# Two attention entries: target partitions of the spread reads, one read per nested tensor, and stores from two queues

**Profiler page.** One profiled execution on the slowest core, in us unless ns is written; L12 is line 12 of the kernel. 1 busy time (PEld: TensorE's weight loads), 2 busy tenths in 40 slices (PEclk: granted clock), 3 DMA queues, 4 the chain that ended last, 5 costly groups with the idle time before them and its releaser, 6 DMA issues.

```text
span 3341.8 us, 91251 instructions
## 1 busy us (share of the span) xinstructions
PE 2744.1 (82%) x39796; PEld 1438.6 (43%) x39796; DVE 1828.4 (55%) x3413; ACT 1426.8 (43%) x3099; POOL 648.7 (19%) x700
## 2 busy tenths in 40 slices
PE   3478888898877978889887889878888798887987
PEld 1365324742256412664136632365324652256412
DVE  4445565465654656537655457555665466654354
ACT  1234454435444354344624437343454435444252
POOL 0131221211121211212203121121221212122210
PEclk8699888998799987999979998899988998799997
DMA  3211222012220123201331022211222012320111
GB/s 101 59 22 49 46 59 54 15 48 48 65 49 12 48 48 66 54 5 57 59 68 35 22 67 52 60 22 49 43 61 54 15 49 47 65 46 12 57 32 32
DMA packets 227742, 154.72 MB, mean 46 GB/s; under 512 B 179976, under 2 KB 206856, under 8 KB 220432
## 3 DMA queue, kind: packets, MB, share of 16 engines
q1 hardware_dynamic: 222736, 136.29, 17.4%
q10 hardware_dynamic: 4608, 12.59, 2.3%
HBM read 107.85 MB, written 41.21 MB: 45 GB/s over the span
## 4 chain that ended last, share of the span: by engine, by line
PE 65%; DVE 17%; DMA 6%; issue 6%; ACT 3%; SPq 3%; ACTq 1%; POOL 0%; DVEq 0%
PE bank L974 7%; PE bank L683 5%; PE bank L1036 4%; PE bank L962 4%; PE bank L911 4%; PE bank L575 3%; PE bank L702 3%; PE bank L902 3%; PE bank L903 3%; PE bank L639 3%; DMA arenaA<-heads_scratch 3%; PE bank L1015 3%; PE bank L1050 2%; PE bank L698 2%; PE bank L669 2%
## 5 line engine op out<-in xcount | busy, mean ns | idle before, releaser
L1291 ACT ACTIVATE arenaB<-bank,arenaB 128x512 f32<-128x512 f32 x512 | 346.9, 685 | 202.1 <-DVE arenaB L1709 195.8
L1709 DVE TENSOR_REDUCE arenaB<-bank 128x2 f32<-128x1024 f32 x256 | 311.5, 1222 | 219.2 <-PE bank L962 219.2
L1495 DVE TENSOR_TENSOR arenaB<-bank,W 128x256 f32<-128x256 f32 x384 | 159.6, 422 | 339.0 <-PE bank L683 333.6
L683 PE MATMUL bank<-arenaB 64*64 64x64 f32 x6144 | 246.6, 232 | 69.9 <-DVE arenaA L1539 51.1
L1440 DVE SCALAR_TENSOR_TENSOR arenaA<-bank,W,arenaA 128x511 f32<-128x511 f32 (+2 forms) x384 | 286.3, 747 | 22.9 <-ACT arenaA L1131 4.8
L974 PE MATMUL bank<-arenaB 128*1 128x512 f32 x1024 | 274.3, 630 | 22.3 <-DVE arenaB L1714 22.3
L702 PE MATMUL bank<-arenaB 64*64 64x64 f32 x6144 | 247.9, 232 | 33.4 <-issue 17.2
L575 PE MATMUL bank<-W 128*128 128x512 f32 x548 | 275.1, 641 | 0.0
L1896 POOL TENSOR_TENSOR arenaB<-arenaB,arenaA 128x512 f32<-128x512 f32 x120 | 152.1, 1273 | 622.5 <-DMA arenaA<-comb_scratch 377.7
L1144 ACT ACTIVATE arenaB<-bank 128x256 f32<-128x256 f32 x384 | 146.8, 385 | 272.1 <-PE bank L702 223.4
L683 PEld LDWEIGHTS bank<-arenaB 64*64 64x64 f32 x6144 | 219.9, 146 | 94.4 <-DVE arenaA L1539 58.9
(11 more groups left out here) (234 smaller groups left out, 5137.5 us busy)
## 6 DMA issues: line engine op xcount, KB each, us to landing
arenaA<-comb_scratch SPq DMA_DIRECT2D x24, 1280.0 KB, 9.1
l_scratch<-arenaB SPq DMA_DIRECT2D x32, 512.0 KB, 2.7
heads_scratch<-arenaB SPq DMA_DIRECT2D x96, 128.0 KB, 1.8
arenaB<-gamma_scratch SPq DMA_DIRECT2D x16, 640.0 KB, 7.9
arenaB<-eg_scratch SPq DMA_DIRECT2D x32, 256.0 KB, 10.4
A<-l_scratch SPq DMA_DIRECT2D x512, 4.0 KB, 1.7
arenaB<-x_scratch SPq DMA_DIRECT2D x512, 4.0 KB
arenaA<-eg_scratch SPq DMA_DIRECT2D x16, 512.0 KB, 7.4
```

The costliest lines, as they stand in the source:

```text
L683: mm = pe.matmul(cell(bank, res_half(e, g), q), L[c][s, q, :], T[s, q, :], start=True, stop=True)
L1291: ex = sc.activation(Ering[i % 8], ps[PAIR_BANK[p % 3] + t][:, :], ACT.Exp, bias=mcol[:, i % 8:i % 8 + 1], scale=-1.0, accum_out=zcol[:, i ...
L1495: ve.tensor_tensor(Wm[:, 4 * g:4 * g + 4, :], group(bank, g).rearrange("a (q t) -> a q t", q=4), mask, ALU.mult).then_inc(w_ev.sem, 1)
L1709: ve.tensor_reduce(mcol[:, 2 * (p % 4):2 * (p % 4) + 2], both(bank), AX, ALU.min).then_inc(a_m.sem, 1)
```

**Timings so far.**

| | before |
|---|---|
| median of 3 runs | 3339.5 us (3334.59 to 3339.61) |
| profiled execution, its time | 3343.62 us |
| its span | 3341.8 us |
| granted TensorE clock, mean | 0.898 |
| PE busy | 2744.1 us (82%) |
| DVE busy | 1828.4 us (55%) |
| ACT busy | 1426.8 us (43%) |
| POOL busy | 648.7 us (19%) |
| DMA | 154.72 MB, mean 46 GB/s |

**Reference program.**

```python
def _L1_attn_ref(X_embed, Wq, bq, Wk, bk, Wv, bv, Wo, bo):
    ...
    Q = X_embed @ Wq + bq
    K = X_embed @ Wk + bk
    V = X_embed @ Wv + bv
    Q = Q.reshape(N, heads, L, dh)
    ...
    scale = np.float32(1.0 / np.sqrt(H))
    Q = Q * scale
    K = K * scale
    scores = jnp.einsum('neax,nebx->neab', Q, K)
    A = jax.nn.softmax(scores, axis=2)
    Out = jnp.einsum('neab,neax->neax', A, V)
    ...

def _L1_ffn_ref(x, router_prob, ...):
    ...
    q = q.reshape(b, t, h, dh).transpose(0, 2, 1, 3)
    k = k.reshape(b, t, h, dh).transpose(0, 2, 1, 3)
    ...
    attn = jnp.einsum('bhqd,bhkd->bhqk', q, k) * scale
    attn = jax.nn.softmax(attn, axis=-1)
    ...
```

**Modification.** In the first attention the third group of 16 rows is read to partitions 64-79 in place of 32-47. GpSimd fills partitions 32-63 with zeros in every batch, after its last product of the experts; its copies and the score matmuls take 80 rows in place of 48. In the nested attention each part is stored once for each of its places (12 stores of 128 KB a batch in place of 6), so that one read of 96 rows per tensor takes the place of six reads of 16 rows; it waits for all three parts. In both attentions SyncE keeps the stores of part 0 of k, part 0 of q and part 1 of k; ScalarE issues part 1 of q and the two last parts, behind its casts.

```diff
@@ signals
-        b_wr = [Signal(f"b_part{i}_stored", 16) for i in range(6)]
+        b_wr = [Signal(f"b_part{i}_stored", 16 * (3 - i % 3)) for i in range(6)]
+        x_zero = Signal("attn_zero_rows", 1)
...
-        b_dma = Signal("b_spread", 12 * 16)
+        b_dma = Signal("b_spread", 2 * 16)
...
-        def attn_stores(sp, b):
-
-            for part in range(3):
-                for t in (1, 0):
-                    if part < 2:
-                        sp.wait_ge(a_cast.sem, a_cast.at(b, 2 * part + 2 - t))
-                    else:
-                        sp.wait_ge(a_dve.sem, a_dve.at(b, 6 - t))
-                    for i in range(6):
-                        if (Q_PARTS, K_PARTS)[t][i] == part:
-                            sp.dma_start(head_d[t, 128 * i:128 * i + 128, :], (qsp, ksp)[t][part]).then_inc(a_wr[3 * t + part].sem, 16)
...
-                    sp.dma_start(part_d[3 * t + part, :, :], (qsp, ksp)[t][part]).then_inc(b_wr[3 * t + part].sem, 16)
+        def attn_store(eng, b, t, part):
+
+            if part < 2:
+                eng.wait_ge(a_cast.sem, a_cast.at(b, 2 * part + 2 - t))
+            else:
+                eng.wait_ge(a_dve.sem, a_dve.at(b, 6 - t))
+            for i in range(6):
+                if (Q_PARTS, K_PARTS)[t][i] == part:
+                    eng.dma_start(head_d[t, 128 * i:128 * i + 128, :], (qsp, ksp)[t][part]).then_inc(a_wr[3 * t + part].sem, 16)
+
+        def nested_store(eng, b, t, part):
...
+            for i in range(6):
+                if (Q_PARTS, K_PARTS)[t][i] == part:
+                    eng.dma_start(nest_d[t, 128 * i:128 * i + 128, :], (qsp, ksp)[t][part]).then_inc(b_wr[3 * t + part].sem, 16)
@@ attn_reads
-                    eng.dma_start(rows_in[16 * g:16 * g + 16, :].rearrange("x (b a z) -> x b a z", b=2, a=2)[:, :, a, :],
+                    x0 = (0, 16, 64)[g]
+                    eng.dma_start(rows_in[x0:x0 + 16, :].rearrange("x (b a z) -> x b a z", b=2, a=2)[:, :, a, :],
@@ nested_reads
             for part in range(3):
-                eng.wait_ge(b_wr[3 * t + part].sem, b_wr[3 * t + part].at(b, 16))
-                for i in range(6):
-                    if order[i] == part:
-                        eng.dma_start(rows_in[16 * i:16 * i + 16, :],
-                                      part_d[3 * t + part, :, :].rearrange("(x g) t -> x (g t)", g=8)
-                                      ).then_inc(b_dma.sem, 16)
+                stored = b_wr[3 * t + part]
+                eng.wait_ge(stored.sem, stored.at(b, stored.per))
+            eng.dma_start((QHrow, KHrow)[t][0:96, :], nest_d[t, :, :].rearrange("(x g) z -> x (g z)", g=8)).then_inc(b_dma.sem, 16)
@@ SyncE (the nested stores likewise)
-                attn_stores(sp, b)
+                attn_store(sp, b, 1, 0)
+                attn_store(sp, b, 0, 0)
+                attn_store(sp, b, 1, 1)
                 attn_reads(sp, b, 0)
@@ TensorE
                 keep_warm(12)
+                pe.wait_ge(x_zero.sem, x_zero.at(b, 1))
                 pe.wait_ge(a_in[0].sem, a_in[0].at(b, 96))
...
-                                       KXe[u][0:48, 512 * (i % 4) + 128 * k:512 * (i % 4) + 128 * k + 128],
-                                       QX[0:48, :, 32 * g:32 * g + 32], start=True, stop=True)
+                                       KXe[u][0:80, 512 * (i % 4) + 128 * k:512 * (i % 4) + 128 * k + 128],
+                                       QX[0:80, :, 32 * g:32 * g + 32], start=True, stop=True)
@@ ScalarE (the nested stores likewise)
                 casts(b, a_dve, a_cast)
+                attn_store(sc, b, 0, 1)
+                attn_store(sc, b, 1, 2)
+                attn_store(sc, b, 0, 2)
                 sc.wait_ge(a_mm.sem, a_mm.at(b, 3))
@@ GpSimd
+                po.wait_ge(f_pool.sem, f_pool.at(b, NE - 2))
+                po.memset(A[32:64, 8192:16384], 0.0).then_inc(x_zero.sem, 1)
+                po.wait_ge(x_zero.sem, x_zero.at(b, 1))
                 po.wait_ge(a_in[1].sem, a_in[1].at(b, 96))
...
-                    po.tensor_copy(KXe[g // 4 % 2][0:48, 512 * (g % 4):512 * (g % 4) + 512].rearrange("a (e t) -> a e t", e=16),
-                                   KX[0:48, :, 32 * g:32 * g + 32]).then_inc(a_kx.sem, 1)
+                    po.tensor_copy(KXe[g // 4 % 2][0:80, 512 * (g % 4):512 * (g % 4) + 512].rearrange("a (e t) -> a e t", e=16),
+                                   KX[0:80, :, 32 * g:32 * g + 32]).then_inc(a_kx.sem, 1)
```

More of the change, by code:

```diff
@@ L257, in build @@
         head_d = nc.dram_tensor("heads_scratch", [2, 6 * 128, S], BF16, kind="Internal").ap()
-        part_d = nc.dram_tensor("parts_scratch", [6, 128, S], BF16, kind="Internal").ap()
+        nest_d = nc.dram_tensor("nested_scratch", [2, 6 * 128, S], BF16, kind="Internal").ap()
         max_d = nc.dram_tensor("max_scratch", [32, 128], BF16, kind="Internal").ap()
@@ L340, in build @@
         block = ctx.enter_context(nc.Block())
-        def attn_stores(sp, b):
-            for part in range(3):
-                for t in (1, 0):
-                    if part < 2:
-                        sp.wait_ge(a_cast.sem, a_cast.at(b, 2 * part + 2 - t))
-                    else:
-                        sp.wait_ge(a_dve.sem, a_dve.at(b, 6 - t))
-                    for i in range(6):
-                        if (Q_PARTS, K_PARTS)[t][i] == part:
-                            sp.dma_start(head_d[t, 128 * i:128 * i + 128, :], (qsp, ksp)[t][part]).then_inc(a_wr[3 * t + part].sem, 16)
[L354 to L361, removed]
-                    sp.dma_start(part_d[3 * t + part, :, :], (qsp, ksp)[t][part]).then_inc(b_wr[3 * t + part].sem, 16)
+        def attn_store(eng, b, t, part):
[7 more added lines that the diff above has]
+        def nested_store(eng, b, t, part):
+            if part < 2:
+                eng.wait_ge(b_cast.sem, b_cast.at(b, 2 * part + 2 - t))
+            else:
+                eng.wait_ge(b_dve.sem, b_dve.at(b, 6 - t))
+            for i in range(6):
+                if (Q_PARTS, K_PARTS)[t][i] == part:
+                    eng.dma_start(nest_d[t, 128 * i:128 * i + 128, :], (qsp, ksp)[t][part]).then_inc(b_wr[3 * t + part].sem, 16)
         def attn_reads(eng, b, t):
@@ L377, in nested_reads @@
         def nested_reads(eng, b, t):
-            order, rows_in = ((Q_PARTS, QHrow), (K_PARTS, KHrow))[t]
             for part in range(3):
-                eng.wait_ge(b_wr[3 * t + part].sem, b_wr[3 * t + part].at(b, 16))
-                for i in range(6):
-                    if order[i] == part:
-                        eng.dma_start(rows_in[16 * i:16 * i + 16, :],
-                                      part_d[3 * t + part, :, :].rearrange("(x g) t -> x (g t)", g=8)
-                                      ).then_inc(b_dma.sem, 16)
+                stored = b_wr[3 * t + part]
+                eng.wait_ge(stored.sem, stored.at(b, stored.per))
+            eng.dma_start((QHrow, KHrow)[t][0:96, :], nest_d[t, :, :].rearrange("(x g) z -> x (g z)", g=8)).then_inc(b_dma.sem, 16)
         @block.sync
@@ L522, in sequence @@
                     later_decays(b + 1)
-                nested_stores(sp, b)
+                nested_store(sp, b, 1, 0)
+                nested_store(sp, b, 0, 0)
+                nested_store(sp, b, 1, 1)
                 nested_reads(sp, b, 0)
@@ L1006, in _ @@
                     pe.wait_ge(l_ok.sem, l_ok.at(b * NC + NC + 3, 1))
-                pe.wait_ge(b_dma.sem, b_dma.at(b, 12 * 16))
+                pe.wait_ge(b_dma.sem, b_dma.at(b, 2 * 16))
                 pe.wait_ge(b_dve.sem, b_dve.at(b, 6))
@@ L1300, in _ @@
                 casts(b, b_dve, b_cast)
+                nested_store(sc, b, 0, 1)
+                nested_store(sc, b, 1, 2)
+                nested_store(sc, b, 0, 2)
                 nested_reads(sc, b, 1)
```

**Forecast.** TensorE was taken to wait on the first attention's DMA reads, limited by their target partitions. 40 us there plus 12 us nested made 52 us, giving 3288 us, 3258 to 3314 in 8 of 10 cases.

**After the run.** New time over old: 1.0075, so slower.

| | before | after |
|---|---|---|
| median of 11 runs each, side by side | 3332.08 us | 3357.72 us |
| ratio, 95% interval | | 1.0075 (1.0055 to 1.0094): slower |
| span of the profiled execution | 3341.8 us | 3355.1 us |
| DMA | 154.72 MB | 161.01 MB |

The account below looks back on a forecast made before the run.

Parts of the forecast that it names:

- The 40 us: First attention's reads: third group moved, drain 6.3 us instead of 12.3, net 5 us a batch, times eight.
- 1 us a batch: First attention: stores moved from SyncE cost 0.45 us each on ScalarE ahead of its key reads, about 1 us lost.
- hidden: Zero fill on GpSimd: about 7 us, costing nothing because GpSimd otherwise waits 33 us a batch for the reads.
- The nested part: Nested attention: one read over 96 partitions despite doubled store bytes, gaining 1.5 us a batch, 12 us in all.
- stream the same 512 columns: First attention's score matmuls: 80 rows instead of 48 stream the same number of columns; no cost was counted.
- The rival: DMA engines or HBM bound the drain: first attention gains nothing, nested costs 2 us a batch, 3356 us; slower given 0.04.

**Why the prediction was wrong.**

Forecast was 3288 us, faster by 52: 40 from a quicker drain of the first attention's reads, 12 from the nested attention. Measured was a ratio of 1.0075, slower by 25 us. The 40 us did not come, and two costs that the sum had at 1 us a batch and at nothing took 26 and 22 us.

**The main cause of the loss: a small store in the tail of the k reads.** The prediction let the handed-over stores cost 1 us a batch on ScalarE and took the earlier end of SyncE's queue as free. It was not. Behind its q reads SyncE issues the gate stores, three stores of the next batch's gate values: two of 32 KB and one of 128 single floats (`gl_scratch`). Issues before and after in the first batch (start us, us):

```profile
376.45 5.73 SPq L352 DMA_DIRECT2D heads_scratch<-arenaB  x12
381.70 4.40 ACTq L373 DMA_DIRECT2D arenaA<-heads_scratch  x6
382.30 4.58 SPq L373 DMA_DIRECT2D arenaA<-heads_scratch  x6
386.93 1.04 SPq L416 DMA_DIRECT2D gamma_by_half<-u  x1
388.01 0.43 SPq L417 DMA_DIRECT2D gl_scratch<-u  x1
```

```profile
375.07 4.01 SPq L351 DMA_DIRECT2D heads_scratch<-arenaB  x8
378.17 1.92 ACTq L351 DMA_DIRECT2D heads_scratch<-arenaB  x4
379.55 4.40 SPq L373 DMA_DIRECT2D arenaA<-heads_scratch  x6
381.21 1.67 ACTq L373 DMA_DIRECT2D arenaA<-heads_scratch  x2
382.98 2.58 ACTq L373 DMA_DIRECT2D arenaA<-heads_scratch  x4
384.00 0.57 SPq L412 DMA_DIRECT2D gamma_by_half<-u  x1
384.62 0.43 SPq L413 DMA_DIRECT2D gl_scratch<-u  x1
```

Before, SyncE issued the next batch's gate stores after ScalarE's last k read (386.10 us); after, they go out before it (384.62 against 385.56), since SyncE has four stores less and ScalarE four more. The data of these stores follow the q reads on SyncE's queue: the last q packet ended at 395.5 us before and at 390.8 after, the last k packet at 394.5 and 394.1. So the 128 single floats now move beside the last k reads, where before they moved after them. The completions of these reads, on which GpSimd's copies and so TensorE wait, come at 399.07 us though the data stopped flowing at 394. It happens in all seven batches that have a next one, about 5 us each (24.6 to 26.2 us from first store to first score matmul); the eighth, without gate stores, takes 20.5. With that one store held until k was in place, and the rest as in the change but for what SyncE issues behind it, this stretch fell from 197.6 to 166.0 us over the eight batches, and the ratio to the kernel before from 1.0075 to 0.9993: 0.82%, 27 us, more than the whole loss. What SyncE issues behind it, four copies of 8 KB, is not to blame: the kernel before had the same late completion in two of its eight batches (25.4 and 24.7 us), there of the q reads, and issued these copies only after the reads had landed. Why those two batches were hit, and how 512 bytes hold up the completions of other transfers, no run here shows.

**The zero fill was not hidden.** "Hidden" was argued from GpSimd's idle time alone; the fill's size was right (about 7 us, measured 6.92). It starts while VectorE and TensorE finish the experts, and one VectorE operation, for the next batch's gates, between the update of x and the layer norm, lasts until the fill ends: 3.04 us in place of 0.18. In the first batch (start us, us):

```profile
357.86 6.92 POOL L1905 MEMSET arenaA<- 32x8192 f32 x1
361.80 3.03 DVE L1408 TENSOR_SCALAR u<-u 128x64 f32<-128x64 f32 x1
```

The layer norm comes later, TensorE stands idle in it for 2.85 us, and from 368.41 us on its granted clock is at the lower of its two levels for 6.8 us: a mean of 0.76 from the update of x to the first store, in place of 1.00 (windows of the first batch, before and after; PE busy, granted clock, DMA share, GB/s):

```profile
366.20:376.40 10.20, 8.77 (x31) 1.00 0.01 2
```

```profile
361.10:375.10 14.00, 10.37 (x29) 0.76 0.01 2
```

That is 22 us over the batches (103.5 against 81.5). With all three gate stores held until k was in place the ratio to the kernel before was 0.9989; with the fill moved behind VectorE's splits as well, the stretch was 81.5 us again and the ratio 0.9888. So the change without these two costs is 1.1% faster than the kernel before, though its reads drain no quicker. The Trainium skill, page "SBUF — State Buffer", section "Who interferes with whom", says that VectorE and GpSimd share one pair of SBUF ports, held for a whole instruction, and that a tensor_scalar in a two-port mode waits for it; the trace agrees (the operation ends with the fill), and operations of other kinds under the same fill, such as the update of x at 0.75 us, kept their length.

**The drain of the first attention's reads: the step that was to bring 40 us brought nothing.** The prediction took the target partitions, 0 to 47, for the limit of these reads, and the rate of the stores, 250 GB/s, for what they would reach without it: 6.3 us a batch in place of 12.3. With the third group on partitions 64-79 the 1.57 MB still took 12.6 us, 125 GB/s, against 12.5 in the kernel before; with the rows put back to 32-47 in the changed kernel, 12.7. The place gains nothing. Each read still reaches only 16 partitions, wherever they lie. In the kernel before with reads of 48 partitions, they drained at 155 GB/s, 10.2 us a batch. The Trainium skill, page "SBUF — State Buffer", section "Can I just issue two DMAs to hit both halves?", says that two transfers to different halves run hardly faster than one; the traces agree, and the prediction had used that page's map of ports without this part of it. What limits the wider read was not settled.

**The nested part came out in size.** Put at 12 us, it measured 14.6 us less from first nested store to first nested score matmul, and 0.9972 of the time (9 us) when tried alone. The 12 us had been read from the score matmuls' waits for issue and for the parts, 19.0 us; of those only 5.9 went, so part of the agreement is luck. DMA traffic of the kernel before, then after, 470-490 us in slices of 0.5 us:

```profile
GB/s 0 0 0 0 0 53 209 0 78 205 504 131 133 86 217 283 232 275 217 318 256 115 131 131 148 115 115 131 148 131 164 98 156 82 221 401 246 57 0 33
```

```profile
GB/s 0 0 0 0 0 0 0 0 260 262 264 262 262 295 336 350 334 338 199 0 49 197 147 377 328 246 213 311 262 229 295 164 229 303 401 336 107 33 0 1
```

The twelve reads of 16 rows, 1.57 MB, take 11.5 us a batch (137 GB/s) there too; the two reads of 96 rows 6.9 us (230 GB/s; the last slices of both lines hold another store as well), which more than pays for twice the stores.

**80 rows were not neutral.** They "stream the same 512 columns", but the first attention's score loop took 486.9 us in place of 498.1 with them, and with 48 rows put back and no fill 503.9. This hid part of the loss.

**The rival's number came by luck.** The prediction's way to the other side, 3356 us, lies 2 us from the measured median. It had the reads right in that they gained nothing, but took its loss from the doubled nested stores, which gained; the measured loss came from the small store and from the fill.

**What to carry to other kernels.**

A queue that is relieved issues its next transfers earlier: look up what those are, and whether a store of many single values then falls beside a read that something waits for. GpSimd's idle time does not make an operation on it free: look at what VectorE does in the same microseconds. And try to widen a single transfer before spreading narrow ones over other partitions: moving a 16-row read elsewhere gave nothing, one read over 96 rows 1.7 times the rate.

**What the runs showed of the hardware that was not expected.**

The granted clock in the first attention's score loop went with the number of rows. In the four kernels with 80 rows (32 of them zeros) all 32 loops took 60.2 to 61.8 us; in the four with 48 rows the 32 loops took 60.5 to 65.9. Windows over one loop each, before, with 48 rows put back into the change, and after (us; PE busy, granted clock, DMA share, GB/s):

```profile
1203.00:1267.60 64.60, 60.30 (x266) 0.87 0.09 21
1604.00:1664.60 60.60, 56.66 (x266) 0.93 0.09 23
```

```profile
1195.50:1260.20 64.70, 60.56 (x266) 0.87 0.09 21
```

```profile
1208.90:1270.20 61.30, 57.16 (x266) 0.92 0.09 23
```

The long loops are those with a mean granted clock of 0.87, a longer share at the lower of the two levels. It is not the stall ahead of the loop, since the loops stayed short with the fill moved. Whether it is the number of rows itself, the place of the third group or the fill, which all four have, was not tried apart.

A store of 128 floats, 512 bytes in all, held up other transfers' completions by about 5 us, where stores of 32 KB in the same place did not. In the kernel before, its values moved after the last k packet in all seven batches, and k was never late; with the change they moved before it, and k was late in seven of seven, and in six of seven with the rows put back on 32-47 (first store to first score matmul 24.9 us or more, and 20.6 in the seventh). What spared that one stays open.
